# The slot table of an attention pipeline: projection of unit 1, output weights and second-batch rows in other slots

## The diff under test

Only the order and place of work change. A function `projection_at` gives unit 1 slots of its own for everything from its projection to its low halves, 13 slots earlier than the table has it for the other units. The load of the output weights is the first of the loop's loads, and their conversion is in slot 1. The second batch's rows (x) are normalized in slot 22 of units 0 and 1, and their statistics and roots come 11 slots earlier. Several entries of the table move by one slot.

```diff
--- before.py
+++ after.py
@@ -63,23 +63,25 @@
 NMP = len(MPIECES)
 
 
-QK_AT = (-44, -37)
+QK_AT = (-45, -37)
 ROPE_AT = (-43, -36)
-SUM_AT = (-42, -34)
-HIGH_AT = (-39, -32)
-LOW_AT = (-37, -30)
-MAX_AT = {-28: 0, -25: 1, -24: 2, -23: 3, -21: 4, -19: 5, -17: 6, -15: 7, -14: 8, -10: 9, -9: 10, -8: 11}
-NEGATE_AT, ROWS_AT = -7, -6
+SUM_AT = (-42, -33)
+HIGH_AT = (-38, -31)
+LOW_AT = (-37, -29)
+MAX_AT = {-28: 0, -25: 1, -24: 2, -23: 3, -21: 4, -18: 5, -17: 6, -15: 7, -14: 8, -10: 9, -9: 10, -8: 11}
+NEGATE_AT, ROWS_AT = -8, -6
 V_AT, VHIGH_AT, VLOW_AT = -5, -5, -2
-VALUES_AT = {6: (0, (0, 1, 2, 3)), 12: (0, (4,)), 13: (0, (5,)), 14: (0, (6,)), 16: (0, (7,)), 21: (1, (0, 1, 2, 3)), 23: (1, (4,)), 24: (1, (5,)), 25: (1, (6,)), 26: (1, (7,))}
+VALUES_AT = {6: (0, (0, 1, 2, 3)), 12: (0, (4,)), 13: (0, (5,)), 14: (0, (6,)), 17: (0, (7,)), 21: (1, (0, 1, 2, 3)), 23: (1, (4,)), 24: (1, (5,)), 25: (1, (6,)), 26: (1, (7,))}
 NORMAL_AT = {7: (0, 0), 18: (0, 1), 22: (1, 0), 27: (1, 1)}
-CONTEXT_AT, CONTEXT_LOW_AT = {24: 0, 29: 1}, {25: 0, 30: 1}
-OUTPUT_AT, ADD_AT = {27: 0, 32: 1}, {28: 0, 33: 1}
+CONTEXT_AT, CONTEXT_LOW_AT = {24: 0, 29: 1}, {26: 0, 30: 1}
+OUTPUT_AT, ADD_AT = {28: 0, 32: 1}, {29: 0, 32: 1}
 FIRST_SLOT, END_SLOT = QK_AT[0], SLOTS * (NU - 1) + max(ADD_AT) + 1
 
-X_AT = {SLOTS * i + 16: 2 + i for i in range(2)}
-W_AT = {SLOTS * u + QK_AT[0] - 4: u for u in range(1, NP_)}
-WO_SLOT, ROOTS_SLOT = 3, -27
+X_AT = {SLOTS * i + 22: 2 + i for i in range(2)}
+
+SECOND = (-13, -13)
+W_AT = {SLOTS * u + QK_AT[0] - 4 + (SECOND[0] - 1 if u == 1 else 0): u for u in range(1, NP_)}
+WO_SLOT, ROOTS_SLOT = 1, -38
 PART_HIGH_AT = {6: 0, 11: 1, 18: 2, 25: 3}
 PART_LOW_AT = {7: 0, 12: 1, 19: 2, 27: 3}
 STATS_AT = {SLOTS * (NU - 1) + 9: 0, SLOTS * (NU - 1) + 10: 1, SLOTS * (NU - 1) + 29: 2}
@@ -88,6 +90,13 @@
 def unit_at(g, local):
     n, s = divmod(g - local, SLOTS)
     return n if s == 0 and 0 <= n < NU else None
+
+
+def projection_at(g, table, c):
+    if g == SLOTS + table[c] + SECOND[c]:
+        return 1
+    n = unit_at(g, table[c])
+    return None if n == 1 else n
 
 
 def events(g, table):
@@ -99,8 +108,9 @@
 for _g in range(FIRST_SLOT, END_SLOT):
     for _n, _i in events(_g, MAX_AT):
         PAIR["max", _n, _i] = len(PAIR)
-    for _n, _c in events(_g, {QK_AT[0]: 0, QK_AT[1]: 1}):
-        PAIR["qk", _n, _c] = len(PAIR)
+    for _c in range(2):
+        if projection_at(_g, QK_AT, _c) is not None:
+            PAIR["qk", projection_at(_g, QK_AT, _c), _c] = len(PAIR)
     for _n, _j in events(_g, OUTPUT_AT):
         PAIR["output", _n, _j] = len(PAIR)
     if _g - 3 in X_AT:
@@ -306,12 +316,11 @@
             sp.wait_ge(s_emb[1], 16 * GT)
             sp.dma_start(rc[:], rope_c).then_inc(s_rope_tab, 16)
             sp.dma_start(rs[:], rope_s).then_inc(s_rope_tab, 16)
+            sp.dma_start(wo_sb.rearrange("p u n -> p (u n)"), wo).then_inc(s_wo, 16)
             for n in range(-2, NU):
                 first = PARTS_PER_UNIT * n
                 if n + 3 < NP_:
                     load_pair(n + 3)
-                if n == 0:
-                    sp.dma_start(wo_sb.rearrange("p u n -> p (u n)"), wo).then_inc(s_wo, 16)
                 if n >= 0:
                     store_part(first)
                     load_part(first + 1)
@@ -381,8 +390,8 @@
 
             for g in range(FIRST_SLOT, END_SLOT):
                 for c in range(2):
-                    if unit_at(g, SUM_AT[c]) is not None:
-                        rope_sum(unit_at(g, SUM_AT[c]), c)
+                    if projection_at(g, SUM_AT, c) is not None:
+                        rope_sum(projection_at(g, SUM_AT, c), c)
                 if 0 <= g < SLOTS * NU:
                     low_halves(g // SLOTS, g % SLOTS)
 
@@ -456,8 +465,8 @@
                 for n, half in events(g, CONTEXT_AT):
                     context(n, half)
                 for c in range(2):
-                    if unit_at(g, HIGH_AT[c]) is not None:
-                        high_half(unit_at(g, HIGH_AT[c]), c)
+                    if projection_at(g, HIGH_AT, c) is not None:
+                        high_half(projection_at(g, HIGH_AT, c), c)
                 if g == ROOTS_SLOT:
                     row_roots(nc, act, 2, s_var, s_std, norm)
                     row_roots(nc, act, 3, s_var, s_std, norm)
@@ -619,8 +628,9 @@
                     scores(g // SLOTS, g % SLOTS)
                 for n, i in events(g, MAX_AT):
                     max_piece(n, i)
-                for n, c in events(g, {QK_AT[0]: 0, QK_AT[1]: 1}):
-                    project(n, c)
+                for c in range(2):
+                    if projection_at(g, QK_AT, c) is not None:
+                        project(projection_at(g, QK_AT, c), c)
                 for n, j in events(g, OUTPUT_AT):
                     output(n, j)
                 if g - 3 in X_AT:
@@ -745,8 +755,8 @@
             dve.sem_inc(ctx_free, 1)
             for g in range(FIRST_SLOT, END_SLOT):
                 for c in range(2):
-                    if unit_at(g, ROPE_AT[c]) is not None:
-                        rope_products(unit_at(g, ROPE_AT[c]), c)
+                    if projection_at(g, ROPE_AT, c) is not None:
+                        rope_products(projection_at(g, ROPE_AT, c), c)
                 for n, j in events(g, ADD_AT):
                     residual(n, j)
                 for n, i in events(g, MAX_AT):
@@ -754,8 +764,8 @@
                 for n, half in events(g, CONTEXT_LOW_AT):
                     context_low(n, half)
                 for c in range(2):
-                    if unit_at(g, LOW_AT[c]) is not None:
-                        low_half(unit_at(g, LOW_AT[c]), c)
+                    if projection_at(g, LOW_AT, c) is not None:
+                        low_half(projection_at(g, LOW_AT, c), c)
                 if unit_at(g, VLOW_AT) is not None:
                     value_low(unit_at(g, VLOW_AT))
                 if unit_at(g, NEGATE_AT) is not None:
```

## The program it belongs to

```python
h = jnp.take(W, x, axis=0)                      # x (2, 1024) ids, W (50257, 256)
h = h + attn(_layernorm(h), wqkv, wo)
h = h + moe(_layernorm(h), router_w, gate_w, up_w, down_w)

# attn: 16 heads of 64, sequence 1024
qkv = jnp.einsum('bsh,hf->bsf', x, wqkv).reshape(b, s, 3, H, D)
q, k, v = (qkv[:, :, 0], qkv[:, :, 1], qkv[:, :, 2])
q = rope_alternate(q, pos) / jnp.sqrt(D)
k = rope_alternate(k, pos)
logits = jnp.einsum('bqhd,bkhd->bhqk', q, k)
probs = jax.nn.softmax(logits + causal, axis=-1)
ctx = jnp.einsum('bhqk,bkhd->bqhd', probs, v).reshape(b, s, H * D)
return jnp.einsum('bsf,fh->bsh', ctx, wo)

# moe: 8 experts of 704, the top 2 of each token
top_w, top_idx = jax.lax.top_k(jax.nn.softmax(x @ router_w.T), 2)
w_te = jnp.einsum('tk,tke->te', top_w, onehot(top_idx))
g = jnp.einsum('th,eih->tei', x, gate_w)
u = jnp.einsum('th,eih->tei', x, up_w)
return jnp.einsum('tei,ehi,te->th', jax.nn.silu(g) * u, down_w, w_te)
```

## Where the time went without the edit

| what | value |
|---|---|
| time, median of 3 (lowest to highest) | 1021.58 us (1018.7 to 1022.2) |
| profiled execution's own time | 1022.69 us |
| its span | 1021.0 us |
| mean granted TensorE clock | 0.923 |
| PE busy | 842.8 us (83%) |
| DVE busy | 652.6 us (64%) |
| ACT busy | 536.0 us (53%) |
| POOL busy | 590.6 us (58%) |
| PE busy, 30 to 55 us / 55 to 80 us / 80 to 105 us | 7.64 / 17.76 / 16.34 us of 25 |
| granted clock in the same | 0.60 / 0.65 / 0.80 |
| PE busy, 205 to 305 us / 305 to 405 us | 90.42 / 90.02 us of 100 |
| PE waits for "DVE h L728" / "DVE m L712", 205 to 605 us | 9.7 us, 10 times / 12.5 us, 11 times |

### One profiled run, no edit

One profiled execution on the slowest core, in us unless ns is written; L12 is line 12 of the kernel. 1 busy time (PEld: TensorE's weight loads), 2 busy tenths in 40 slices (PEclk: granted clock), 3 DMA queues, 4 the chain that ended last, 5 costly groups with the idle time before them and its releaser, 6 DMA issues. The chain is left out here.

```text
span 1021.0 us, 23845 instructions
## 1 busy us (share of the span) xinstructions
PE 842.8 (83%) x9133; PEld 602.7 (59%) x9133; DVE 652.6 (64%) x1011; ACT 536.0 (53%) x1167; POOL 590.6 (58%) x568
## 2 busy tenths in 40 slices
PE   1366786898998998998998898875359999999994
PEld 1124464665666665666666576654337777777773
DVE  5464767788888878878877977656733333333332
ACT  2204565676767667666676666784323333333331
POOL 7113746588778769769778768682024444433331
PEclk9667898999999999999999999997569999999998
DMA  4324334345544444444345435323993222222221
GB/s 151 94 70 130 106 101 125 105 129 159 149 122 141 123 136 131 125 143 140 114 131 150 128 108 149 99 78 141 331 423 77 42 42 42 42 42 41 43 37 21
DMA packets 82924, 119.08 MB, mean 117 GB/s; under 512 B 7840, under 2 KB 66336, under 8 KB 81664
## 3 DMA queue, kind: packets, MB, share of 16 engines
q1 hardware_dynamic: 74560, 105.22, 33.5%
q0 software_dynamic: 8256, 12.33, 6.8%
HBM read 73.29 MB, written 44.17 MB: 115 GB/s over the span
## 5 line engine op out<-in xcount | busy, mean ns | idle before, releaser
L374 POOL TENSOR_TENSOR probs<-p,probs 128x512 f16<-128x512 f32 (+3 forms) x384 | 392.1, 1043 | 159.6 <-ACT probs L425 156.6
L424 ACT ACTIVATE p<-st 128x512 f32<-128x512 f32 (+3 forms) x384 | 191.6, 499 | 110.4 <-PE st L564 62.3
L705 DVE TENSOR_REDUCE mx<-pair 128x2 f32<-128x1024 f32 (+1 forms) x192 | 180.4, 953 | 98.4 <-PE pair L545 88.2
L425 ACT ACTIVATE probs<-st 128x512 f16<-128x512 f32 (+3 forms) x384 | 193.4, 504 | 0.0
L562 PE MATMUL st<-stack 128*128 128x512 f16 (+3 forms) x384 | 129.5, 337 | 29.0 <-ACT probs L425 27.8
L964 POOL DMA_INDIRECT out<-work,slot_token x39 | 61.6, 1579 | 155.0 <-DVE work L1263 155.0
L1111 PE MATMUL bank<-w_experts,x_halves 128*128 x936 | 148.6, 316 | 0.6 <-issue 0.6
L542 PE MATMUL pair<-stack 128*128 128x512 f16 (+3 forms) x384 | 105.3, 338 | 44.5 <-DVE h L728 12.6
L582 PE MATMUL ctx<-v,probs 128*128 128x65 f16 x3456 | 133.4, 195 | 0.2 <-POOL probs L374 0.2
L582 PEld LDWEIGHTS ctx<-v,probs 128*128 128x128 f16 x3456 | 122.8, 98 | 15.9 <-issue 1.1
L564 PE MATMUL st<-aug 65*128 65x512 f16 (+3 forms) x384 | 129.9, 338 | 0.0
(11 more groups left out here) (148 smaller groups left out, 1285.2 us busy)
## 6 DMA issues: line engine op xcount, KB each, us to landing
part<-wexp SPq DMA_DIRECT2D x64, 272.0 KB, 3.4
w_split<-part SPq DMA_DIRECT2D x64, 272.0 KB, 2.6
w_experts<-w_split SPq DMA_DIRECT2D x8, 2176.0 KB, 18.3
qk_rows<-high SPq DMA_DIRECT2D x32, 256.0 KB, 2.8
qk_rows<-low SPq DMA_DIRECT2D x32, 256.0 KB, 2.5
stack<-qk_rows SPq DMA_DIRECT2D x32, 256.0 KB, 3.6
stack<-qk_rows SPq DMA_DIRECT2D x64, 128.0 KB, 3.5
aug<-qk_rows SPq DMA_DIRECT2D x32, 256.0 KB, 4.5
```

Of the source, the lines that this page charges most:

```text
L374: nc.gpsimd.tensor_tensor(p16[1][:, s // NPC, c:c + w], p32[:, s % RING, 0:w], p16[0][:, s // NPC, c:c + w], ALU.subtract).then_inc(plo_do ...
L424: nc.scalar.activation(p32[:, s % RING, 0:w], st_ps[s % 2][:, 0:w], ACT.Exp)
L425: nc.scalar.activation(p16[0][:, s // NPC, c:c + w], st_ps[s % 2][:, 0:w], ACT.Exp).then_inc(st_free, 1)
L705: nc.vector.reduce_max(mx[:, :, hf].rearrange("p (h q) -> p h q", h=2)[:, :, qt], pair_ps[PAIR["max", n, i] % 2][:, :, 0:w], AX.X).then_in ...
```

## On the chip

New time over old: 0.9577, so faster.

The changed kernel takes 979.22 us (median, 974.84 to 980.1) against 1021.79 us for the kernel before (median of four runs, the three of the table above among them): 42.6 us less, ratio 0.9577, 95% interval 0.9548 to 0.9607. The profiled execution took 974.84 us, the lowest of its kernel, with a span of 973.1 us, so differences of spans (47.9 us here) run some us above those of medians. The mean granted clock rose from 0.923 to 0.953.

A forecast was written before the change was run, and what follows sets the result against it. Where the change acts, a chain of single operations was taken as the bound, not an engine's total work. Gains of 8 + 5.5 + 4 = 17.5 us, of 1021.58 us, gave 1004 us, range 996 to 1013 us.

The forecast's parts named there:

- 8 us before the first score tile: Unit 0's row maxima up to the negated maximum: unit 1's projections and the second batch's statistics move; net gain 8 us.
- 5.5 us for the output weights: Weights arrive during the prologue, removing ScalarE's 6.76 us wait and TensorE's 5.27 us wait for exponentials; gain 5.5 us.
- 4 us for the second batch's rows: Rows leave slot 16 for slot 22, twice; waits of 4.71 and 3.37 us there, work only moved; 4 us in all.
- nothing from unit 2 on: Moved slots hardly change VectorE's order and TensorE is some 90% busy: zero gain, with a spread of a few us.
- the delayed negated maximum as the first of the two waits: In slot 16 the second batch's rows held the negated maximum back 4.71 us, before the next pair bank's 3.37 us.
- 7 us for the projection: Unit 1's first projection with its two products leaves unit 0's row maxima for idle TensorE time: about 7 us gained.
- 3 for the rest: Second batch's statistics (about 3.8 us of VectorE) leaving unit 0's maxima, and earlier weight preparation: another 3 us gained.
- 2 for a later start of the maxima: Statistics and unit 1's products come ahead of unit 0's low halves and delay its reload: about 2 us lost.
- The way to the other side: New output and projection order: TensorE waits 1.6 us more per unit in fourteen units, 22 us, giving 1026 us; slower 0.03.

## Looking back

### Why the prediction failed on the size

The forecast was 1004 us, 996 to 1013 us, faster with 0.94, made up of 8 us before the first score tile, 5.5 us for the output weights, 4 us for the second batch's rows and nothing from unit 2 on. Faster was right; 979.22 us lies outside the range, since the last two terms were far too small.

**Main cause of the outcome.** About 40 us of the 42.6 us come from four separate places, and three quarters of them from two waits that sit in slots where other work queues behind them: the second batch's rows in slot 16 (16.1 us when put back alone, with units 0 and 1 at 48.43 and 47.69 us instead of 37.04 and 39.48), and ScalarE's early high half, its float16 copy of the rotated q and k (14.0 us when put back with the rope sum before it and the low half behind it; 9.7 us when the high half alone was moved in the kernel before). The other two, unit 1's projection among unit 0's maxima and the late output weights, gave 7.6 and 3.5 us when each was put back alone. The sum is 41.2 us, close to the whole; with 4 to 6 us of uncertainty in each part it does not show that they overlap nowhere.

**Counting zero from unit 2 on was a wrong step, and it missed its mechanism outright.** The ground given was that the order of VectorE's work hardly changes and that TensorE is 90% busy; VectorE's busy time there did stay (335.11 and 335.56 us in units 3 to 13), but the prediction did not look at the order of ScalarE's work. Before, ScalarE reached the high half of the second 512 tokens one slot before GpSimd's rope sum was ready and waited 1.31 us with a slot's two instructions of exponentials behind it; TensorE lost 0.64 us on a score bank in every unit. That wait came 0.76 us of work after the 1.14 us wait for the negated maximum, and in 7 of the 11 units from 3 to 13 the granted clock then fell from its upper level (2.4 GHz) to the lower (1.2 GHz) for part of the unit: such a unit typically took 38.04 us, the others 36.41 us. After, the exponentials go first and a typical unit takes 35.79 us. Moving that one entry alone in the kernel before brought units 3 to 13 from 412.72 to 398.36 us in the trace and the kernel 9.7 us down (7 to 13 us by its interval); with its sum and low half it was 11.3 us. So the entry is shown to be the cause; that the second wait is what brings the clock down rests on their coming and going together in all of these kernels. The Trainium skill, "TensorE: Matmul & The Clock Gate", section "Architectural detail: the array is 16× 32×32, not 1× 128×128", has ScalarE's queue as strictly first in, first out. The trace agrees: in the kernel before, the exponential at 323.49 us starts only as the high half of 322.52 us, 1.06 us long, ends, though the last matmul of its scores had started at 321.69 us and took 0.38 us. The Trainium skill, the same page, section "A second HAM failure mode: psum-queue depth-cycling", tells of a kernel in which short idles between groups of matmuls, as banks are cycled through, make the clock fall again and again. The trace agrees in the units where the clock fell, with 1.14 and 0.64 us of idleness ahead of a value projection of 4.37 us instead of 2.84 us; in 4 of the 11 units the same idleness left it up.

**Counting 4 us in all for the second batch's rows was mis-sized by a factor of four.** The waits around one visit, 4.71 and 3.37 us, come to 16.2 us in two visits, and the prediction took a quarter of that on the ground that the work is only moved and not removed; putting the rows back cost 16.1 us. But what cost time was not the work. It was that slots 16 to 20 hold, one behind the other, the rows, their transposes, the value projection on the other pair bank, and the next maximum on the first bank again, so that TensorE can only wait. With the rows back in slot 16 the transposes waited 4.41 us, the projection took 4.90 us at the low clock, and the next bank came 3.37 us late; in slot 22 the transposes wait 1.28 us, some 2.4 us of other matmuls lie before the bank is wanted again, and the wait then is 1.19 us. Both visits count in full: 11.4 us in unit 0 and 8.2 us in unit 1 of that trace. The prediction also named the delayed negated maximum as the first of the two waits: with the negation ahead of the rows the wait for it was 1.1 us, yet unit 1 was as long as before (47.69 and 47.96 us) and so was unit 0 but for its wait for the output weights (48.43 us, and 53.43 us with 5.27 us of waiting), so that was a symptom and not the cause.

**The 8 us net for the projection and statistics that leave unit 0's maxima held.** The first exponential came 8.95 us earlier (75.57 against 84.52 us). The split held too: the forecast was 7 us for the projection and 3 for the rest, less 2 for a later start of the maxima. Between the first row maximum and the negated one, 6.7 us belong to the projection and 3.7 us to the statistics, by the trace of the kernel with the projection alone put back, and the stretch starts 1.3 us later. Some luck is in this: two kernels that do all this work in the order of the kernel before had their first exponential at 81.27 and 85.49 us, a spread of 4.2 us.

**The 5.5 us for the output weights held in the trace.** With the load late again unit 0 was 5.56 us longer; by the times it was 3.5 us, with 4 us of uncertainty.

**The way to the other side, a wait for a pair bank longer by 1.6 us in each unit, did not come.** TensorE's wait for the residual of the output, about 1.0 us a unit, is the same before and after (9.7 us in 10 times before, 9.3 us in 10 times after, each in a window of the steady units).

**What was given back.** From unit 3 to 13 one would add 11 units of 0.63 us for the wait and 7 falls of the clock of 1.63 us each, 18.3 us, and 14.9 us were measured. Unit 6 of the kernel after took 37.71 us at the full clock, and there ScalarE waited 4.9 us once for a part of the expert weights from DMA, with exponentials behind it. The units 14 and 15 took 56.5 to 64.0 us in the different kernels, with the longest wait of the same kind (ScalarE 4.9 us for such a part), which may be some of why differences of spans and of medians are a few us apart. What decides when such a transfer lands late was not tested.

### What to carry to other kernels

In a slotted pipeline an instruction placed one slot too early can cost more than its own wait, as everything behind it on that in-order engine waits too: check for each moved entry, on every engine, what it waits for and what it stands in front of. Price repeated small waits on TensorE twice, once as idle time and once for what the granted clock does behind them; compare the durations of the same matmul group from unit to unit. And a visitor that takes a bank should be followed by enough other matmuls before that bank's next turn.

### What the runs showed that was not expected

- A wait of 1.13 us for the negated maximum in each unit, with one of 1.0 us for the residual some 10 us before it, left the clock at 1.00 through units 3 to 13; with 0.64 us more, 0.76 us of work later, it fell in 7 of 11 units, and put back into the changed kernel, in 6 of 11. Why not in all is open: units 2, 3, 4, 7 and 10 of the kernel before had both waits and kept the clock (their value projection took 2.84 us).
- The price of one such fall is steady: in four of the seven units 38.04 against 36.41 us a unit, and 34.58 against 32.95 us of TensorE's busy time, 1.63 us in both.
- ScalarE waited 0.68 us for GpSimd in every unit of the changed kernel without visible cost, with the exponentials that TensorE's banks need ahead of that wait: units 3 to 13 took 397.81 us, and 398.36 us in the kernel with the high half alone moved, where it does not wait.
